# Where the probability tiles of layer one are summed: GpSimd or VectorE

**Trace summary.** How to read it: one execution, slowest core, us unless ns; L and a number is a source line. 1 busy time by engine, 2 the same in 40 slices (tenths; PEclk the granted TensorE clock), 3 DMA queues, 4 the chain that set the end, 5 groups by cost and what they waited for, 6 DMA issues and landing times.

```text
span 557.5 us, 9657 instructions; the slowest of 8 cores (553.5 to 557.5 us)
## 1 busy us (share of the span) xinstructions
PE 525.4 (94%) x3550; PEld 422.1 (76%) x3550; DVE 377.9 (68%) x672; ACT 297.8 (53%) x577; POOL 291.2 (52%) x228
## 2 busy tenths in 40 slices
PE   1699999999999999999999999999999979999877
PEld 1588777878778787787677888778778867776567
DVE  5895747767477674767935457488766746788864
ACT  2456555464554645637364745656464636565631
POOL 5431565736457365573975005675756553777600
PEclk9999999999999999999999999999999988999969
DMA  7623304031040310303121002121221371120000
GB/s 193 179 52 73 75 1 96 1 81 43 11 96 1 85 39 22 85 11 77 37 55 34 29 20 69 31 70 36 63 64 35 101 214 44 36 60 11 0 2 20
DMA packets 21980, 31.40 MB, mean 56 GB/s; under 512 B 3373, under 2 KB 15918, under 8 KB 21678
## 3 DMA queue, kind: packets, MB, share of 16 engines
q1 hardware_dynamic: 21934, 30.79, 21.4%
HBM read 15.53 MB, written 0.26 MB: 28 GB/s over the span
## 4 chain that ended last, share of the span: by engine, by line
PE 85%; DVE 8%; DMA 3%; ACT 1%; issue 1%; SPq 1%; DVEq 0%; ACTq 0%
PE attn_out L820 18%; PE work L874 13%; PE scores L800 11%; PE work L888 11%; PE max_scores L837 9%; PE scores L806 9%; DVE part_max L1165 3%; DMA k_one<-k_both 2%; PE work L900 2%; PE work L926 2%; PE scores L888 2%; PE max_scores L994 2%; PE work L918 1%; DMA v_sb<-x 1%; PE scores L975 1%; DVE v_sb L1146 1%
## 5 line engine op out<-in xcount | busy, mean ns | idle before, releaser
L773 POOL TENSOR_TENSOR sums<-sums,probs 128x512 f32<-128x512 f32 (+1 forms) x194 | 252.4, 1301 | 102.6 <-ACT probs L1020 93.7
L1020 ACT ACTIVATE probs<-scores 128x512 f32<-128x512 f32 (+1 forms) x232 | 133.6, 598 | 94.8 <-PE scores L806 77.8
L1165 DVE TENSOR_REDUCE part_max<-max_scores 128x1 f32<-128x512 f32 (+2 forms) x256 | 147.0, 627 | 28.8 <-PE max_scores L837 26.9
L800 PE MATMUL scores<-q_hi,k_both 128*128 128x256 f32 (+1 forms) x464 | 129.4, 302 | 0.4 <-ACT probs L1020 0.4
L806 PE MATMUL scores<-q_lo,k_one 65*128 65x256 f32 (+1 forms) x464 | 120.9, 284 | 3.3 <-DMA k_one<-k_both 3.3
L1222 DVE TENSOR_TENSOR k_both<-work,k_both 64x512 fp32r<-64x512 f32 (+2 forms) x122 | 76.6, 628 | 56.6 <-ACT k_both L1074 55.2
L800 PEld LDWEIGHTS scores<-q_hi,k_both 128*128 128x128 f32 (+1 forms) x464 | 87.2, 188 | 24.7 <-issue 19.4
L820 PE MATMUL attn_out<-probs,v_sb 128*64 128x256 f32 x824 | 104.1, 387 | 0.0
L806 PEld LDWEIGHTS scores<-q_lo,k_one 65*128 65x128 f32 (+1 forms) x464 | 87.5, 189 | 5.8 <-DMA k_one<-k_both 3.6
L1074 ACT CAST k_both<-work 64x512 fp32r<-64x512 f32 (+2 forms) x122 | 64.9, 532 | 31.4 <-PE work L874 30.1
L773 POOL TENSOR_TENSOR sums<-probs 128x512 f32<-128x512 f32 x16 | 20.6, 1285 | 114.2 <-ACT probs L1020 110.6
(11 more groups left out here) (160 smaller groups left out, 703.9 us busy)
## 6 DMA issues: line engine op xcount, KB each, us to landing
k_one<-k_both SPq DMA_DIRECT2D x64, 128.0 KB, 2.3
k_one<-k_both SPq DMA_DIRECT2D x48, 100.0 KB, 2.2
v_sb<-x SPq DMA_DIRECT2D x4, 512.0 KB, 6.6
w_v<-wv SPq DMA_DIRECT2D x8, 256.0 KB, 2.6
w_q<-wqk SPq DMA_DIRECT2D x16, 128.0 KB, 2.3
w_k_raw<-wqk SPq DMA_DIRECT2D x16, 128.0 KB, 2.3
w_o<-wo SPq DMA_DIRECT2D x16, 128.0 KB, 2.0
v_sb<-wp SPq DMA_DIRECT2D x1, 2048.0 KB, 10.3
```

What stands on the lines that cost most here:

```text
L773: nc.gpsimd.tensor_tensor(acc, probs[0:rows, (g - 1) % RING, :] if t == 1 else acc, probs[0:rows, g % RING, :], ALU.add).then_inc(sums_add ...
L800: nc.tensor.matmul(dst, k_both[b][a][:, cut], q_hi[b][a][:, :], start=True, stop=False)
L1020: nc.scalar.activation(probs[0:m, g % RING, :], score_banks[g % 2][0:m, :], ACT.Exp, scale=SCALE).then_inc(probs_ready, 1)
L1165: nc.vector.tensor_reduce(part_max[:, a * Q_TILES + i, j:j + 1], max_banks[n % 3][:, 0:width], AX.X, ALU.max).then_inc(max_taken, 1)
```

**Starting point.**

| | us |
|---|---|
| time, median of 3 runs | 561.02 (560.24 to 562.35) |
| time of the profiled execution | 559.93 |
| its span, slowest core | 557.5 (cores 553.5 to 557.5) |
| busy: TensorE matmul | 525.4 (94%) |
| busy: TensorE weight load | 422.1 (76%) |
| busy: VectorE | 377.9 (68%) |
| busy: ScalarE | 297.8 (53%) |
| busy: GpSimd | 291.2 (52%) |

**Task.**

```python
def _attn(xq, xc, Wq, Wk, Wv, Wo, bo):          # 16 heads of 64
    q, k, v = (xq @ Wq), (xc @ Wk), (xc @ Wv)    # reshaped to heads
    scores = jnp.einsum('bnhd,bshd->bhns', q, k) * scale
    attn = jax.nn.softmax(scores, axis=-1)
    out = jnp.einsum('bhns,bshd->bnhd', attn, v)
    return out @ Wo + bo
x = _attn(_ln(x, g1, b1), _ln(x, g1, b1), Wq1, Wk1, Wv1, Wo1, bo1) + x
x = _attn(_ln(x, g2, b2), context, Wq2, Wk2, Wv2, Wo2, bo2) + x
x = _geglu_ff(_ln(x, g3, b3), Wp, bp, Wf, bf) + x
```

**Patch.** In layer one GpSimd no longer adds the tiles; VectorE does. Its addition of tile t-1 stands ahead of the VectorE jobs of tile step t, and that of a unit's last tile ahead of the jobs of the next unit's first step. In layer two GpSimd adds as before.

```diff
--- before.py
+++ after.py
@@ -759,7 +759,7 @@
                 if step.tile is None:
                     continue
                 u, t = step.tile
-                if not 0 < t < added_tiles(u):
+                if layer_of(u) == 0 or not 0 < t < added_tiles(u):
                     continue
                 g = tile_number(u, t)
                 rows = LAYERS[layer_of(u)].tile_keys[t]
@@ -1297,7 +1297,27 @@
                     nc.vector.tensor_scalar(norm_stage[:, i, :], x_own[:, i, :], moments[:, i, 0:1], rstd[:, i:i + 1],
                                             ALU.subtract, ALU.mult).then_inc(normalised, 1)
 
+            def add_tile(u, t):
+
+                if not 0 < t < added_tiles(u):
+                    return
+                g, acc = tile_number(u, t), sums[:, u % 2, :]
+                if t == 1 and u >= 2:
+
+                    dve.wait_ge(work_ready, number["sum", u - 2] + 1)
+                if t > 1:
+                    dve.wait_ge(sums_added, adds_through(u, t - 1))
+                dve.wait_ge(probs_ready, g + 1)
+                nc.vector.tensor_tensor(acc, probs[:, (g - 1) % RING, :] if t == 1 else acc,
+                                        probs[:, g % RING, :], ALU.add).then_inc(sums_added, 1)
+
             for step in STEPS:
+                if step.tile is not None:
+                    u, t = step.tile
+                    if layer_of(u) == 0 and t > 0:
+                        add_tile(u, t - 1)
+                    elif 0 < u <= PAIRS and t == 0:
+                        add_tile(u - 1, LAYERS[0].steps - 1)
                 for job in step.vector:
                     job_part(job)
```

**Outcome.** Slower: a run takes 3.2% more time than it did.

| | before | after |
|---|---|---|
| time, us (median of 4 runs) | 560.63 (559.76 to 562.35) | 578.90 (578.73 to 579.26) |
| ratio | | 1.0323, 95% interval 1.0297 to 1.0349 |
| span of the profiled execution, us | 557.5 | 576.7 |
| busy VectorE, us | 377.9 | 439.8 |
| busy GpSimd, us | 291.2 | 140.3 |

The account below looks back on a forecast made before the run. TensorE was taken to bound the kernel from 86 to 246 us. The 561 us before, plus 5 us lost there, 1 us ahead of it and 2 us from 246 to 278 us, gave 569 us, range 561 to 581 us.

Parts of the forecast that it names:

- Taking the additions off GpSimd removes nothing from the path: Layer one: nobody on the path waits for GpSimd's sums; ScalarE's exp waited only 2.2 us over the whole span.
- An addition takes 0.69 us on VectorE: From 86 to 246 us, 71 additions, about 1.28 us each on GpSimd, take 0.69 us each on VectorE, adding 49 us.
- The cast of w_k gives back 4 us in five units: From 86 to 246 us: if GpSimd's activity stretches the 1225 ns cast, five casts give VectorE back 4 us.
- 1 us lost for each pair of heads: Layer one, at the maxima where TensorE waits for VectorE: 5 us lost from 86 to 246 us, 1 us before it.
- 2 us lost from 246 to 278 us: VectorE's 24.45 us there plus 11.0 us for 16 additions make 35.5 us in 32; 2 us lost.
- the light stretch behind: Behind 278 us VectorE has only 15.72 us of work, the reason given for losing just 2 us from 246 to 278.
- The casts shrink and the additions fit in VectorE's idle time: Rival, 86 to 246 us: additions fit into VectorE's 50.1 idle us, time stays 561 us; within 0.5% given 0.18.

**Why the prediction was wrong in size and right in direction.**

The prediction said 569 us and the kernel took 578.9: 18.3 us slower where 8 us had been forecast. The time lay within the range of 561 to 581 us, near its end, only because the range was wide: the sum that was to give it came out at less than half of the loss.

**The main cause of the measured outcome** is VectorE's queue in the steps that hold the maxima: TensorE waits there for VectorE's reductions, 12.9 us on its weight loads from 88 to 262 us of the kernel after, 0.8 us in the same work before. (A unit is a pair of heads; units 0 to 7 are layer one, and between their tiles stand the maxima and projections of the next unit.) TensorE may be three banks of maxima ahead of VectorE, and each of those steps now asks VectorE for 0.69 us more. With the additions of these steps alone given back to GpSimd (tiles 1 to 10 of each unit, while VectorE still adds tiles 11 to 15) the kernel took 561.56 us beside 561.22 for the kernel before, and that wait was back at 0.8 us. With all additions on VectorE, but each reduction of layer one cut to half its columns, from 0.683 to 0.418 us, it took 564.07 us beside 560.66. Both tests, one on the additions and one on the reductions, point to the same queue.

**"Taking the additions off GpSimd removes nothing from the path": right.** ScalarE's exp waited 2.2 us in the whole span for GpSimd before and as long after, where only layer two is left to GpSimd. The kernel that leaves GpSimd tiles 1 to 10 and takes tiles 11 to 15 off it gained nothing either (561.56 us).

**"An addition takes 0.69 us on VectorE": right**, 0.687 us measured, with GpSimd idle beside it.

**"The cast of w_k gives back 4 us in five units": right.** It fell from 1225 to 286 ns, 4.7 us. GpSimd's work had stretched it. The page "SBUF — State Buffer" of the Trainium skill, section "Who interferes with whom", names a pair of SBUF ports that VectorE and GpSimd share, held by one instruction at a time; on VectorE a cast can take it, an operation with two inputs in SBUF reads through it, and a reduction on this chip never does. The traces agree: with GpSimd working beside it the cast took 1225 ns for 286 and an addition of two SBUF tiles 1092 for 687, while reductions from PSUM took 683 to 685 ns with and without GpSimd.

**"1 us lost for each pair of heads": the step that failed**, a term mis-sized. It was 2.3 us in each of units 1 to 4, 2.2 us in unit 5 and 0.6 us up to the end of unit 0 (1.4 us in the mean of the eight cores): 12.0 us where 6 had been forecast. The estimate set VectorE's whole demand, 155 us, against a stretch of 160 us, 97% occupied, and put 1 us a unit on it without working it out. The 160 us aren't even five units, which take 171 us before the change (34.6 us three times, 33.9 and 33.6). For unit 2 the same sum gives 92% (22.4 us before, 10.3 added, 0.9 given back, of 34.6), and yet the loss was more than twice the forecast: such a share doesn't tell it. The demand is not spread evenly, and the engine works in order. In unit 2 VectorE is busy 30.8 of 36.9 us after the change, 84%, and yet it works from 124.0 to 148.6 us without a gap, while TensorE waits for it. The largest piece of its idle time stands behind that, 3.0 us before the low part of the queries. The prediction had worked out 2.1 us of VectorE for a step with a pair of maxima, but not for the two steps that hold a chunk of keys as well: 3.46 us each. Behind them TensorE waits 0.84 us within the third pair of maxima, and from the start of that pair to the start of the fourth it takes 5.61 us, where it took 4.51 before: 1.1 us, about half of a unit's loss. The other half, 0.95 us, comes between the fourth and the eighth pair. With each addition moved behind the other VectorE work of its step a unit took up to 0.9 us less and the kernel 574.04 us: the order has a part, the load the larger one.

**"2 us lost from 246 to 278 us": mis-sized too, and by the larger factor.** This is unit 6, which lost 7.2 us on the slowest core and 6.1 us in the mean of all eight: 4.6 us to VectorE on every core and up to 2.7 us more to the clock. The stretch of 32 us that the term was read from began in unit 5 and ended within unit 6, and hid how dense VectorE's work is in unit 6: 23.27 us busy in 28.59 before the change. Adding 15 x 0.69 = 10.3 us gives 33.6 us, 5.0 us above the 28.6. That lies near the 4.6 measured, but by luck: three operations that GpSimd had stretched here (the cast of w_k, the subtraction behind it and `o_norm`) fell from 4.3 to 1.1 us in all, and VectorE was busy for 29.7 us after the change, not 33.6. The unit took 33.2 us even so, as the rest is idle time that the queue can't use. The prediction also let the light stretch behind take up part of the excess, which it did not: TensorE waits for the maxima at once, and unit 7 took 20.9 us before and after.

**What the prediction did not hold at all is the clock.** The waits for VectorE left TensorE idle so often in unit 6 that its granted clock fell from 1.00 to 0.50, 2.4 to 1.2 GHz, for some 3 to 7 us (from means of 0.57 over 4 us on one core, and of 0.62, 0.50 and 0.87 over 4, 3 and 3 us on the slowest). With the scores of nine tiles computed twice there, the clock stayed at 1.00 and the unit took 33.2 us on all eight cores instead of 33.2 to 35.9 (34.7 in the mean). The page "TensorE: Matmul & The Clock Gate" of the Trainium skill, section "What's actually happening", says that activity of the array releases a throttled clock: 2.4 GHz when busy, 1.2 GHz when idle. The traces agree: 0.50 after the waits, 1.00 with the added work in their place. The kernel's own time moved by only 0.5 us with the added work, to 578.38 us: unit 12 of layer two differs by up to 4 us from core to core, and the slowest core sets the time. The mean span of the eight cores fell by 1.7 us, from 574.3 to 572.6. So the clock's part is shown for the unit and for the average core, and for the kernel's time hardly at all.

**The terms together.** In the mean of the eight profiled cores they are 1.4 us up to the end of unit 0, 11.4 in units 1 to 5, 4.6 in unit 6 by VectorE and 1.5 there by the clock: 18.9 us, beside 18.7 us between the mean spans.

**"The casts shrink and the additions fit in VectorE's idle time", the way to 561 us,** failed at its last step. The casts did shrink, and the idle time did about equal the additions (50.1 us for 49), but only 12.5 us of it stood before the reductions (0.5 were left), and the rest lay elsewhere.

**What to carry to other kernels.**

An engine that works in order has spare time only where its queue would reach it. So before work is moved onto it, add up its demand and its partner's between two waits, unit by unit and step by step, and cut the stretches at events of the kernel, not at round times; a mean occupancy says little: a unit in which VectorE is busy for 84% of the time had become 2.3 us longer. Where the work has to move, put it into the steps in which the receiving engine is idle: a third of the additions there cost nothing. And when TensorE is made to wait, look at its granted clock: the wait can be paid for twice.

**What the runs showed of the hardware.**

- VectorE and GpSimd hold each other up on operands in SBUF. With GpSimd adding beside it, VectorE's addition of 512 columns took 1092 ns in the mean against 687 alone, the product of two SBUF tiles of 256 columns 1120 against 425, the cast of 256 columns 1225 against 286. GpSimd's additions went from 1293 to 1381 ns in the mean when VectorE added too. VectorE's operations that read PSUM were not touched: the reductions took 685 and 683 ns, the subtraction of a PSUM and an SBUF tile 688 and 689.
- The kernel in which each engine does all 117 additions took 631.18 us, 52 us more than the one in which VectorE does them alone. It does twice the work, so it doesn't tell what sharing them out costs; shared out by steps, with five of a unit's fifteen in VectorE's idle steps, they cost nothing (561.56 us).
- TensorE's clock fell in unit 6 on all eight cores of the kernel with the additions on VectorE (0.50 to 0.79 in the lowest stretches of 3 or 4 us), at different moments. Where it began to fall before 286 us the unit took 33.2 us; where it fell later it met the products with the values and the unit took 34.8 to 35.9 us. On the slowest core 28 of these products took 4.70 us there and 3.19 at the full clock. More work in that stretch removed the fall.
